# Expert tiles of a mixture of experts: first layer with the weights standing in the array, bias inside the Gelu

**Trace summary.** One profiled execution on the slowest core, in us unless ns is written; L12 is line 12 of the kernel. 1 busy time (PEld: TensorE's weight loads), 2 busy tenths in 40 slices (PEclk: granted clock), 3 DMA queues, 4 the chain that ended last, 5 costly groups with the idle time before them and its releaser, 6 DMA issues. The chain is left out here.

```text
span 6185.3 us, 102994 instructions
## 1 busy us (share of the span) xinstructions
PE 4919.0 (80%) x24220; PEld 3291.6 (53%) x24230; DVE 3805.5 (62%) x6854; ACT 2624.1 (42%) x6588; POOL 3335.4 (54%) x3747
## 2 busy tenths in 40 slices
PE   0889999979999999999993766667777776339980
PEld 0444455568888888888882433322222225326650
DVE  8986566658888888888884655544444444512224
ACT  1678777756666666666661222200000001002220
POOL 1677777767777767676760010177777771230006
PEclk7899999989999999999996888899999996569995
DMA  6556677767777777777774323077677774143337
GB/s 260 212 203 232 249 275 276 274 218 253 254 253 251 254 252 254 254 254 251 253 220 161 134 91 127 30 207 208 208 208 208 208 200 90 63 180 115 115 113 230
DMA packets 402498, 1252.36 MB, mean 202 GB/s; under 512 B 64460, under 2 KB 77984, under 8 KB 401568
## 3 DMA queue, kind: packets, MB, share of 16 engines
q0 software_dynamic: 219200, 721.66, 35.7%
q1 hardware_dynamic: 119904, 296.02, 13.2%
q10 hardware_dynamic: 63360, 234.32, 11.8%
HBM read 843.99 MB, written 407.76 MB: 202 GB/s over the span
## 5 line engine op out<-in xcount | busy, mean ns | idle before, releaser
L824 POOL DMA_INDIRECT p_got<-table_a,p_words x880 | 907.2, 1031 | 578.0 <-DMA p_words<-rows 247.4
L1457 PE MATMUL p_ps_a<-p_got,p_hot 128*128 128x512 f32 x1760 | 825.1, 613 | 319.2 <-DMA p_got<-table_b,p_index 204.9
L361 POOL DMA_INDIRECT rows<-p_stage,p_index x784 | 814.1, 1038 | 407.7 <-issue 346.2
L1429 POOL DMA_INDIRECT p_got<-table_b,p_index x880 | 841.4, 956 | 309.6 <-issue 231.0
L852 PEld LDWEIGHTS p_ps_a<-p_hot,p_m 128*128 128x128 f32 x5280 | 728.5, 192 | 233.4 <-issue 0.9
L887 ACT ACTIVATE p_hot<-p_hot,p_words 128x128 f32<-128x128 f32 x2640 | 820.3, 389 | 14.4
L385 PE MATMUL p_ps_w<-p_wf,p_h 128*128 128x512 f32 x1568 | 822.8, 606 | 0.0
L937 DVE SCALAR_TENSOR_TENSOR p_sums<-p_sums,edge_keep,p_ps_a 128x1024 f32 x441 | 564.7, 1281 | 350.3 <-PE p_ps_a L855 350.3
L1457 PEld LDWEIGHTS p_ps_a<-p_got,p_hot 128*128 128x128 f32 x1760 | 321.3, 192 | 818.4 <-issue 743.4
L855 PE MATMUL p_ps_a<-p_hot,p_m 128*128 128x128 f32 x5280 | 734.0, 275 | 0.0
L852 PE MATMUL p_ps_a<-p_hot,p_m 128*128 128x128 f32 x5280 | 731.8, 275 | 0.0
(11 more groups left out here) (298 smaller groups left out, 7603.8 us busy)
## 6 DMA issues: line engine op xcount, KB each, us to landing
p_words<-rows ACTq DMA_DIRECT2D x440, 520.0 KB, 3.7
rows<-p_zeros SPq DMA_DIRECT2D x98, 520.0 KB, 2.6
packed<-p_zeros SPq DMA_DIRECT2D x53, 512.0 KB, 7.6
p5b_rows<-packed SPq DMA_DIRECT2D x106, 256.0 KB, 2.6
results<-p5b_y SPq DMA_DIRECT2D x106, 256.0 KB, 2.1
agg<-p_sums SPq DMA_DIRECT2D x49, 512.0 KB
p_agg<-agg SPq DMA_DIRECT2D x49, 512.0 KB, 5.2
p_got<-table_a,p_words POOLq DMA_INDIRECT x880, 4.3
```

Of the source, the lines that this page charges most:

```text
L361: nc.gpsimd.indirect_dma_start(out=io["rows"], out_offset=bass.IndirectOffsetOnAxis(ap=index[:, k, c:c + 1], axis=0), in_=stage[:, k, c, : ...
L824: nc.gpsimd.indirect_dma_start(out=got[:, u, c, :], out_offset=None, in_=io["table_a"], in_offset=bass.IndirectOffsetOnAxis(ap=words[:, u, ...
L1429: nc.gpsimd.indirect_dma_start(out=got[:, k, c, :], out_offset=None, in_=io["table_b"], in_offset=bass.IndirectOffsetOnAxis(ap=index[:, k, ...
L1457: nc.tensor.matmul(ps_a[:, g, :], hot[:, u % 2, c, :], got[:, u, c, :], start=(c % 2 == 0), stop=(c % 2 == 1)).then_inc(spent, 1)
```

**Timings so far.**

| what | value |
|---|---|
| time, median of 3 (lowest to highest) | 6187.33 us (6185.1 to 6188.24) |
| time of the profiled execution, and its span | 6187.14 us, 6185.3 us |
| busy in the whole span: PE, DVE, ACT, POOL | 80%, 62%, 42%, 54% |
| stage of the expert tiles: first matmul, end of the last VectorE operation | 5503.17 us, 6006.86 us |
| in it, 5600 to 5700 us: PE, DVE, ACT busy | 95.88, 24.56, 26.61 us |
| same stretch: granted clock of TensorE, DMA share | 1.00, 0.35 |
| mean of one L852 matmul record (float32, 128 columns, edge stage) | 275 ns |

**Reference program.**

```python
h = jnp.einsum('nd,edf->nef', xf, W1) + b1[None]       # d = 512, f = 256
h = jax.nn.gelu(h, approximate=False)
y = jnp.einsum('nef,efd->ned', h, W2) + b2[None]
out = jnp.einsum('ne,ned->nd', comb, y)                # comb is zero but for the 2 chosen experts
```

**Modification.** The first layer swaps its operands: 128x128 blocks of the weights stand and the 128 rows move, so that its output is already turned. A standing operand taken at a register's address is avoided by a copy: VectorE copies the tile's 128x1024 first weights into `own`. The hidden turn and its PSUM buffer go, and with them the separate bias and the copy of the hidden tile: ScalarE's Gelu reads PSUM, adds a bias per partition and writes `hT`, in two halves. The row copy moves from ScalarE to VectorE. The biases are loaded as one per partition instead of broadcast.

```diff
--- before.py
+++ after.py
@@ -1566,7 +1566,8 @@
             sp.dma_start(lower[:, 0, :], io["lower"].to_broadcast([P, E * E])).then_inc(w_in, 16)
 
             sp.dma_start(shared["w1"][:], io["ew1"]).then_inc(x_in, 16)
-            sp.dma_start(shared["b1"][:], io["b1"].to_broadcast([P, E * FF])).then_inc(x_in, 16)
+            with nc.allow_non_contiguous_dma(reason="2048 biases, one per partition"):
+                sp.dma_start(shared["b1"][:], io["b1"].rearrange("o (e p) -> p (o e)", p=P)).then_inc(x_in, 16)
             sp.wait_ge(x_in, 16 * 2)
 
         @block.gpsimd
@@ -1749,7 +1750,6 @@
 
 def expert_tiles(nc, io, shared):
 
-
     with ExitStack() as ctx:
         m = Space(nc, ctx, "p5b")
         ident = shared["const"][:, C_ID:C_ID + P]
@@ -1758,22 +1758,19 @@
         b2 = m.sb("b2", [P, N_EXP * D])
         rows = m.sb("rows", [P, 2, D])
         xT = m.sb("xT", [P, 2, 4, P])
-        hid = m.sb("hid", [P, 2, FF])
+        own = m.sb("own", [P, 2, 4, FF])
         hT = m.sb("hT", [P, 2, 2, P])
         y = m.sb("y", [P, 2, D])
         ps_x = m.psum("ps_x", [P, 2, 512])
         ps_h = m.psum("ps_h", [P, 2, 512])
-        ps_g = m.psum("ps_g", [P, 2, 512])
         ps_y = m.psum("ps_y", [P, 2, 512])
         w_in = m.sem("w_in")
 
         rows_in = [m.sem(f"rows_in{k}") for k in range(2)]
         turned = m.primed("turned")
         xT_ok = m.primed("xT_ok")
+        own_ok = m.sem("own_ok")
         first_ok = m.primed("first_ok")
-        pre_ok = m.primed("pre_ok")
-        hid_ok = m.primed("hid_ok")
-        hturned = m.primed("hturned")
         hT_ok = m.primed("hT_ok")
         second_ok = m.primed("second_ok")
         y_ok = m.primed("y_ok")
@@ -1826,21 +1823,14 @@
                 mm.then_inc(turned, 1)
 
             def first_layer(n, k):
-                e = pe.value_load(tile_expert[0:1, at(n)], min_val=0, max_val=N_EXP - 1)
                 pe.wait_ge(xT_ok, ONE + n + 1)
-                pe.wait_ge(pre_ok, ONE + n - 1)
-                for c in range(4):
-                    mm = nc.tensor.matmul(ps_h[:, k, 0:FF], xT[:, k, c, :],
-                                          w1[:, ds(e, 1), c, :].rearrange("p o f -> p (o f)"),
-                                          start=(c == 0), stop=(c == 3))
-                mm.then_inc(first_ok, 1)
-
-            def turn_hidden(n, k):
-                pe.wait_ge(hid_ok, ONE + n + 1)
+                pe.wait_ge(own_ok, n + 1)
                 pe.wait_ge(hT_ok, ONE + n - 1)
                 for f in range(2):
-                    mm = nc.tensor.transpose(ps_g[:, k, f * P:(f + 1) * P], hid[:, k, f * P:(f + 1) * P], ident)
-                mm.then_inc(hturned, 1)
+                    for c in range(4):
+                        mm = nc.tensor.matmul(ps_h[:, k, f * P:(f + 1) * P],
+                                              own[:, k, c, f * P:(f + 1) * P], xT[:, k, c, :], start=(c == 0), stop=(c == 3), skip_group_check=True)
+                mm.then_inc(first_ok, 1)
 
             def second_layer(n, k):
                 e = pe.value_load(tile_expert[0:1, at(n)], min_val=0, max_val=N_EXP - 1)
@@ -1860,51 +1850,38 @@
                 for k in range(2):
                     n = 2 * i + k
                     first_layer(n + 1, 1 - k)
-                    turn_hidden(n, k)
                     turn(n + 2, k, 16 * (i + 2))
                     second_layer(n, k)
             first_layer(NT - 1, 1)
             for k in range(2):
-                turn_hidden(NT - 2 + k, k)
                 second_layer(NT - 2 + k, k)
 
         @block.scalar
         def _(act):
-            def copy_rows(n, k):
-                act.wait_ge(turned, ONE + n + 1)
-                act.wait_ge(first_ok, ONE + n - 1)
-                nc.scalar.copy(xT[:, k], ps_x[:, k, :].rearrange("p (c n) -> p c n", c=4)).then_inc(xT_ok, 1)
-
             def gelu(n, k):
-                act.wait_ge(pre_ok, ONE + n + 1)
-                nc.scalar.activation(hid[:, k, :], hid[:, k, :], ACT.Gelu).then_inc(hid_ok, 1)
-
-            def copy_hidden(n, k):
-                act.wait_ge(hturned, ONE + n + 1)
+                e = act.value_load(tile_expert[0:1, at(n)], min_val=0, max_val=N_EXP - 1)
+                act.wait_ge(first_ok, ONE + n + 1)
                 act.wait_ge(second_ok, ONE + n - 1)
-                nc.scalar.copy(hT[:, k], ps_g[:, k, 0:FF].rearrange("p (f n) -> p f n", f=2)).then_inc(hT_ok, 1)
-
-            copy_rows(0, 0)
-            gelu(0, 0)
-            copy_rows(1, 1)
-            with act.Fori(0, N2 - 1) as i:
+                nc.scalar.activation(hT[:, k, 0, :], ps_h[:, k, 0:P], ACT.Gelu, bias=b1[:, ds(2 * e, 1)])
+                nc.scalar.activation(hT[:, k, 1, :], ps_h[:, k, P:2 * P], ACT.Gelu, bias=b1[:, ds(2 * e + 1, 1)])\
+                  .then_inc(hT_ok, 1)
+
+            with act.Fori(0, N2) as i:
                 for k in range(2):
-                    n = 2 * i + k
-                    copy_hidden(n, k)
-                    gelu(n + 1, 1 - k)
-                    copy_rows(n + 2, k)
-            copy_hidden(NT - 2, 0)
-            gelu(NT - 1, 1)
-            copy_hidden(NT - 1, 1)
+                    gelu(2 * i + k, k)
 
         @block.vector
         def _(dve):
-            def first_bias(n, k):
+            def copy_rows(n, k):
+                dve.wait_ge(turned, ONE + n + 1)
+                dve.wait_ge(first_ok, ONE + n - 1)
+                nc.vector.tensor_copy(xT[:, k], ps_x[:, k, :].rearrange("p (c n) -> p c n", c=4)).then_inc(xT_ok, 1)
+
+            def take_weights(n, k):
                 e = dve.value_load(tile_expert[0:1, at(n)], min_val=0, max_val=N_EXP - 1)
-                dve.wait_ge(first_ok, ONE + n + 1)
-                dve.wait_ge(hturned, ONE + n - 1)
-                nc.vector.tensor_tensor(hid[:, k, :], ps_h[:, k, 0:FF], b1[:, ds(e * FF, FF)], ALU.add)\
-                  .then_inc(pre_ok, 1)
+                dve.wait_ge(first_ok, ONE + n - 1)
+                nc.vector.tensor_copy(own[:, k].rearrange("p c f -> p (c f)"),
+                                      w1[:, ds(e, 1)].rearrange("p o c f -> p (o c f)")).then_inc(own_ok, 1)
 
             def second_bias(n, k, out_count):
                 e = dve.value_load(tile_expert[0:1, at(n)], min_val=0, max_val=N_EXP - 1)
@@ -1912,13 +1889,15 @@
                 dve.wait_ge(y_out[k], ONE_DMA + 16 * out_count)
                 nc.vector.tensor_tensor(y[:, k, :], ps_y[:, k, :], b2[:, ds(e * D, D)], ALU.add).then_inc(y_ok, 1)
 
-            first_bias(0, 0)
+            for k in range(2):
+                take_weights(k, k)
+                copy_rows(k, k)
             dve.wait_ge(w_in, 32)
             with dve.Fori(0, N2 - 1) as i:
                 for k in range(2):
-                    first_bias(2 * i + k + 1, 1 - k)
+                    copy_rows(2 * i + k + 2, k)
+                    take_weights(2 * i + k + 2, k)
                     second_bias(2 * i + k, k, i)
-            first_bias(NT - 1, 1)
             for k in range(2):
                 second_bias(NT - 2 + k, k, N2 - 1)
 
@@ -1996,7 +1975,7 @@
             w = Space(nc, inner, "p5w")
             shared["tile_expert"] = w.sb("tile_expert", [P, NT], I32)
             shared["w1"] = w.sb("w1", [P, N_EXP, 4, FF])
-            shared["b1"] = w.sb("b1", [P, N_EXP * FF])
+            shared["b1"] = w.sb("b1", [P, N_EXP * FF // P])
             route(nc, io, shared)
             expert_tiles(nc, io, shared)
         combine(nc, io, shared)
```

**Estimate beforehand.** The prediction took TensorE to bound the expert stage: 0.44 + 1.82 + 1.76 = 4.02 us a round, taken as 4.15 with a stall of about 0.1, against 4.55. That gains 0.40 x 106 = 42 us: 6145 us, range 6124 to 6170.

**After the run.** The kernel now needs 0.51% less time.

The changed kernel takes 6154.26 us (median of 6 runs, 6149.01 to 6155.64) against 6186.22 us for the kernel before (6180.3 to 6188.24), a ratio of 0.9949 with a 95% interval of 0.9936 to 0.9961: about 32 us, or 0.5%, less. The profiled execution took 6151.24 us, its span is 6149.3 us.

A forecast was written before the change was run, and what follows sets the result against it.

The forecast's parts named there:

- the stall: TensorE's wait for VectorE's copies before the next first layer: about 0.1 us a round, making the period 4.15 us.
- TensorE bounds the stage: Expert stage before the change: TensorE is the limit, busy for 95.88 of 100 us, 4.55 us a tile.
- The hidden turn is worth 0.22 us: TensorE's two hidden transposes in each round: the change takes them away, saving 0.22 us.
- The wait for ScalarE's copy goes too: Between row turn and second layer: of 0.79 us some 0.35 goes, as the input is ready a round earlier.
- The first layer's 16 records of 128 columns take 1.76 us: First layer on TensorE: records start every 0.11 us with weight loads hidden, so 1.76 us against 1.72.
- TensorE alone would need 4.02 us: One round without stall: 0.44 row turn + 1.82 second layer + 1.76 first layer, a gain of 0.53 us.
- VectorE's row copy and weight copy: VectorE after the row turn: 0.69 us and about 0.69 us, ending about 2.35 us after the turn began; TensorE free at 2.26.
- a plain handover: One of three handovers between engines in VectorE's chain behind the row turn, estimated at 0.1 to 0.15 us.
- ScalarE has room: ScalarE in the expert stage: with two short Gelus it has room and does not set the round.
- The weight copy at 1.38 us, and with it a slower kernel: VectorE's weight copy at the row copy's rate: period 4.84 us, kernel about 6218 us; slower by over 0.2% had chance 0.05.
- The sum: Whole kernel: 0.40 us a tile over 106 tiles, a gain of 42 us, giving 6145 us.
- The range: Kernel time 6124 to 6170 us: low is TensorE alone without stall, high is VectorE's chain 0.2 us longer.

**Why the prediction was right in direction and mechanism, and the stall was sized too small.**

The main cause of the measured gain is on TensorE. A round is one pass of the loop, one tile. It lost the hidden turn (0.22 us), TensorE's wait for ScalarE's copy of the turned tile (0.35 us) and the slow start of the second layer behind that wait (0.10 us). It got back 0.06 us in the first layer itself and 0.33 us as a wait for VectorE with the slow start behind it. So 4.55 us became 4.27, times 104 rounds. That the hidden turn's 0.22 us and VectorE's 0.33 us are causes is shown by runs. That the 0.45 us of waiting went because the second layer needs no copy made in the same round is read from the timelines; no run parts it from the other steps that went with it.

- **TensorE bounds the stage.** Right before the change, if its wait of 0.35 us for ScalarE is counted in, as the forecast did. After it TensorE shows 98% busy and yet VectorE's chain sets the round: two more transposes a round, put where TensorE waits, left the kernel at 6152.03 us, and the same two put into a kernel without that wait cost 23.3 us.
- **The hidden turn is worth 0.22 us.** Right, by the same 23.3 us over 104 rounds.
- **The wait for ScalarE's copy goes too.** Right: the second layer started 0.79 us behind the row turn before, and starts 0.44 us behind it after the change, in every round.
- **The first layer's 16 records of 128 columns take 1.76 us, against 1.72 for 8 of 256, with hidden weight loads.** Right: 1.78 us measured where no wait stands ahead, 0.06 us more than before.
- **TensorE alone would need 4.02 us.** Slightly high. With VectorE's weight copy put ahead of its row copy, TensorE runs back to back at 3.94 us a round and the kernel takes 6119.55 us. The 1.82 us taken for the second layer had 0.10 us of starting after a wait in it; unwaited it is 1.72. The potential was 0.61 us a round, not 0.53.
- **VectorE's row copy and weight copy, for which the next first layer waits, end 2.35 us after the row turn's start, and the stall is about 0.1 us.** The chain's length was right, the stall is the step that failed, in size. Both copies took the forecast 0.69 us, and the first layer starts 2.39 us after the row turn (5704.45 - 5702.06). But TensorE is free at 0.44 + 1.72 = 2.16 and not at 2.26, and then starts slowly behind the wait. In full the chain costs 4.27 - 3.94 = 0.33 us a round. 0.25 us of the chain was a read that the prediction had as a plain handover: VectorE fetches the expert's number between its two copies. With the read put ahead of both, everything else as changed, the kernel took 6124.5 us.
- **ScalarE has room.** Right, although it got a table load of 1283 ns in every second tile, which the prediction did not see. From row turn to row turn the rounds with it take 4.29 us and those without it 4.24, from first layer to first layer both take 4.27. Whether the table load makes this small difference is open, but it does not set the round: with the same loads, and the weight copy first, odd and even rounds alike took 3.94 us.
- **The weight copy at 1.38 us, and with it a slower kernel.** This way to the other side did not come: 694 ns for 1024 columns. The Trainium skill, in "VectorE: DVE Perf Modes", section "What auto-detection actually checks", lets a float32 operation with a single source use both ports when source and destination are in SBUF and their outermost dimensions are both even or equal; the 694 ns here, as many as the 692 ns of the 512 columns from PSUM, agree with it.
- **The sum.** 42 us forecast, 32 measured. A stall of 0.33 instead of 0.1 takes away 24 us, and a TensorE round of 3.94 instead of 4.02 gives 8. The forecast's own terms make 4.02 + 0.1 = 4.12 us, but it went on with 4.15; that gives another 3. That makes 29 us. Outside the rounds the profiled executions differ by another 7, and the two medians are 4 us closer to each other than the profiled executions. So errors that offset each other had a part in how near the forecast came.
- **The range.** Its low end, 6124 us, was said to be TensorE alone with no stall. By the forecast's own 0.53 us over 106 tiles that is 6131 us, and the high end, 0.2 us more, is 6166 and not 6170. The kernel whose TensorE did run with no stall took 6119.55 us, below both.

How much of the gain could be had without the change was tried once: the kernel before with only TensorE's order altered, the first layer put behind the two turns, took 6170.03 us, 16 us less than before. The wait for ScalarE's copy went, but 0.26 us and 0.37 us came back in turn, from one round to the next, at the first layer, where the profile names no cause.

**What to carry to other kernels.**

When a change frees the engine that bounds a loop, the next limit can be the longest chain from one of its instructions to its next: write that chain down with its handovers, and move out of it what does not depend on its start. Here a copy that needed only the expert's number stood behind a copy that needed the row turn, and swapping two lines was worth 35 us (6154 to 6120 us), more than the change itself. Take the price of a block from rows where nothing was waited for: here the second layer took 1.82 us behind a wait and 1.72 without one. And measure a round over several: with two buffers, odd and even rounds can differ, as with 4.34 and 4.47 us in the reordered kernel.

**What the runs showed of the hardware.**

- Two VectorE copies with nothing between them start 0.61 us apart, though their records are 0.69 and 0.68 us long (5702.07 and 5702.68, with the read of the expert's number moved ahead of both). With that register read between them, in the changed kernel, they start 0.86 us apart (5702.79 and 5703.65). The Trainium skill, in "VectorE: DVE Perf Modes", section "The DRAIN you can't avoid", says that after an operation the pipeline is flushed, and that a next operation which is not held back for it starts earlier. The second copy's start, 0.08 us before the first one's record ends, agrees.
- ScalarE's table load stands at the head of the loop body and runs in every pass (49 times in 98 tiles, 1283 ns each), though the loop uses Gelu alone. In the kernel before, with a Gelu ahead of the loop, the timeline has it once at 5504.93 and the loop's groups have none. That the Gelu ahead of the loop makes the difference was not tried. The Trainium skill, in "ScalarE activation tables: per-element evaluation and per-set limits", section "Table sets in the compiler and the runtime", says that the compiler's back end places table loads per block; these rows agree. In this timeline the Gelu follows at once, 1.29 us after the load began:

```profile
5706.66 1.28 ACT L1865 ACT_TABLE_LOAD   x1 [3.60 <-PE p5b_ps_h L1831]
...
5707.95 0.37 ACT L1865 ACTIVATE p5b_hT<-p5b_ps_h,p5w_b 128x128 f32<-128x128 f32 x1
```

- TensorE ran at a granted clock of 1.00, its level of 2.4 GHz, in all seven kernels from 5600 to 5800 us, whether it was busy for 95.88 of 100 us (before) or 100.00 (weights copied first); the denser work did not lower it.
